# A graph layer on one Trainium2 core: blocks of 90 destinations through a ring of five

**Trace summary.** One profiled execution on the slowest core, in us unless ns is written; L12 is line 12 of the kernel. 1 busy time (PEld: TensorE's weight loads), 2 busy tenths in 40 slices (PEclk: granted clock), 3 DMA queues, 4 the chain that ended last, 5 costly groups with the idle time before them and its releaser, 6 DMA issues.

```text
span 1090.9 us, 17531 instructions
## 1 busy us (share of the span) xinstructions
PE 908.7 (83%) x7339; PEld 581.8 (53%) x7340; DVE 504.1 (46%) x951; ACT 306.9 (28%) x598; POOL 40.8 (4%) x46
## 2 busy tenths in 40 slices
PE   0370898888958898988897899998799999599997
PEld 0260868686855768686353455554455554344444
DVE  5779969697765969695045201213301122500001
ACT  2662525252531525252233101112211111400000
POOL 2542000000000000000000000000000000000000
PEclk9965999999988999999699899999799999699999
DMA  6540375766728475764930134332052406346862
GB/s 164 160 113 19 79 309 127 274 181 223 214 59 332 103 308 130 272 177 184 382 118 1 64 148 180 138 127 106 1 212 106 165 1 265 158 192 257 342 266 59
DMA packets 134328, 183.21 MB, mean 168 GB/s; under 512 B 108526, under 2 KB 119247, under 8 KB 122594
## 3 DMA queue, kind: packets, MB, share of 16 engines
q1 hardware_dynamic: 129672, 175.67, 45.8%
q0 software_dynamic: 1008, 3.54, 1.1%
q10 hardware_dynamic: 3562, 2.80, 1.0%
HBM read 117.16 MB, written 64.83 MB: 167 GB/s over the span
## 4 chain that ended last, share of the span: by engine, by line
PE 59%; DVE 27%; issue 6%; ACT 3%; ACTq 2%; DVEq 1%; SPq 1%; DMA 0%
PE psum L1233 19%; PE psum L1316 12%; PE psum L1211 9%; DVE area L843 6%; DVE area L840 4%; DVE area L838 4%; PE psum L1256 3%; PE psum L1257 3%; DVE area L850 2%; DVE sumE L863 2%; PE psum L1246 2%; PE psum L1247 2%; PE psum L1248 2%; PE psum L1260 1%; PE psum L1259 1%
## 5 line engine op out<-in xcount | busy, mean ns | idle before, releaser
L1139 PE MATMUL psum<-area 128*128 128x150 bf16 x1050 | 162.0, 233 | 74.9 <-DVE area L843 61.7
L1233 PE MATMUL psum<-area,hp 128*128 128x450 f16 x1050 | 208.8, 360 | 5.3 <-DVE hp L1049 5.3
L1233 PEld LDWEIGHTS psum<-area,hp 128*128 128x128 bf16 x1050 | 103.8, 99 | 110.7 <-issue 12.5
L1140 PE MATMUL psum<-area 128*128 128x75 bf16 x1050 | 156.9, 200 | 0.0
L1141 PE MATMUL psum<-area 128*128 128x75 bf16 x1050 | 156.4, 197 | 0.0
L1139 PEld LDWEIGHTS psum<-area 128*128 128x128 bf16 x1050 | 102.1, 97 | 88.6 <-ACT area L629 29.5
L1316 PE MATMUL psum<-area,firstAgg 128*128 128x450 f32 x350 | 135.8, 549 | 6.2 <-ACT firstAgg L585 6.2
L843 DVE TENSOR_TENSOR area<-area 128x2280 bf16<-128x2280 bf16 x105 | 140.4, 1337 | 0.0
L627 ACT ACTIVATE area<-psum 128x450 f16<-128x450 f32 x175 | 96.8, 553 | 148.7 <-PE psum L1141 147.9
L1013 DVE SCALAR_TENSOR_TENSOR area<-psum,bgate,area 128x450 f32<-128x450 f32 x21 | 14.4, 685 | 209.1 <-ACT area L660 209.1
L1316 PEld LDWEIGHTS psum<-area,firstAgg 128*128 128x128 f32 x350 | 66.8, 191 | 74.2 <-issue 71.7
(11 more groups left out here) (193 smaller groups left out, 775.7 us busy)
## 6 DMA issues: line engine op xcount, KB each, us to landing
w_dram<-area SPq DMA_DIRECT2D x35, 1125.0 KB, 15.6
area<-c_dram SPq DMA_DIRECT2D x14, 2812.5 KB, 9.6
area<-w_dram SPq DMA_DIRECT2D x7, 5625.0 KB, 16.2
x_all<-in_edge_attr SPq DMA_DIRECT2D x196, 128.0 KB, 3.0
c_dram<-area SPq DMA_DIRECT2D x7, 2812.5 KB, 9.5
rec_dram<-area SPq DMA_DIRECT2D x1, 2240.0 KB, 9.2
out<-x_all SPq DMA_DIRECT2D x6, 256.0 KB
area<-in_dst SPq DMA_DIRECT2D x2, 384.0 KB
```

The source lines that it names most:

```text
L1139: nc.tensor.matmul(ps, lo, K[:, 0:2, :], start=True, stop=False)
L1140: nc.tensor.matmul(ps[:, 1, :], lo, K[:, 2, :], start=False, stop=False)
L1233: last = nc.tensor.matmul(psP[J % 2][:, 0:HALF], hp[q][:, s, :], strmC[n % 3][:, s, :], start=s == 0 and q == 0, stop=s == HI - 1 and q == 2)
```

**Starting point.**

| what | value |
|---|---|
| median of three runs | 1093.72 us |
| profiled execution, its own time | 1093.11 us |
| its span in the trace | 1090.9 us |
| busy: TensorE matmul, VectorE, ScalarE, GpSimd | 908.7, 504.1, 306.9, 40.8 us |
| first one-hot operation of a batch on VectorE (L838) | 67.20 us |
| first window on TensorE (L1139) | 73.11 us |
| first products (L1211) begin | 144.86, 202.96, 260.89, 331.01, 390.41, 448.47, 506.79 us |
| first degree matmul (L1220), end of the edge stage | 521.80 us |

**Task.**

```python
h = relu(layernorm(x))
for k in range(3):
    msg = concat(h[dst], h[src], e, cond) @ U_W[k].T + U_b[k]
    agg = segment_sum(msg, dst, 3125)
    h = gru_cell(agg, h, Wih[k], Whh[k], bih[k], bhh[k])
x = x + h
h = relu(layernorm(x))
w = norm * exp(-(relu(lam) + 1e-4) * dt)
out = x + segment_sum(h[src] * w[:, None], dst, 3125)
```

**Change tried.** A block of 30 windows (90 destinations) takes the place of the turn. stageC and stageW become rings of five blocks, each with its own semaphores for stores. TensorE makes the first product of block b-2 in three parts of 8, 8 and 9 source tiles, one behind each batch of block b; its result has 90 columns. ScalarE copies the product of block b-3 after the first pair of block b, and issues the store of C; SyncE issues the store of W. Edge features are summed per 30 destinations: 1152 edges are loaded from a start read from a table, with their destinations as a second transfer; the one-hot is the stationary operand, so the sums of three times 30 destinations lie along the partitions of one PSUM tile, are copied by ScalarE, transposed by TensorE and copied to a fixed place of sumE. A sum whose edges don't fit in 1152 is made anew at the end. The group tables of the preparation are gone, the rows of the other tables lie in sumE, two subtractions of the node features move from GpSimd to VectorE, and the rare path is entered per block. The reads of C in the rounds take five blocks at a time.

```diff
+BRING = 5
+BBAT = BW // EB
+BPAIR = BW // PAIR
+
+SD = EB * WD
 SW = 32
+EPB = BD // SD
+NSUP = ND // SD
+EJ = 9
+EC = EJ * P
+ERING = 5
...
+CUTS = (0, 8, 16, 25)
...
-        stageC = take(HI * HALF // 2, f16).rearrange("p (s d) -> p s d", s=HI)
+        stageC = take(BRING * HI * BD // 2, f16).rearrange("p (b s d) -> p b s d", b=BRING, s=HI)
         atW = at
-        stageW = take(HBLK * HI * BD).rearrange("p (b s d) -> p b s d", b=HBLK, s=HI)
...
+        stageW = take(BRING * HI * BD).rearrange("p (b s d) -> p b s d", b=BRING, s=HI)
+        ehot = [take(EPB * EJ * SW).rearrange("p (q i c) -> p q i c", q=EPB, i=EJ) for _ in range(2)]
...
-            def load_slot(k):
-                wait(sp, e_used, k - ERING + 1)
...
+            def load_sums(j):
+                e0 = sp.value_load(eStart[0:1, j:j + 1], min_val=0, max_val=E - EC)
+                sp.dma_start(ebuf[:, j % ERING, :, 0:FE],
+                             edge_attr[bass.ds(e0, EC), :].rearrange("(p i) f -> p i f", i=EJ)
+                             ).then_inc(e_in[j % ERING], 16)
+
+            def load_dst(b):
+                for q in range(EPB):
+                    e0 = sp.value_load(eStart[0:1, b * EPB + q:b * EPB + q + 1], min_val=0, max_val=E - EC)
+                    sp.dma_start(edst[:, b % 2, q, :],
+                                 dst[bass.ds(e0, EC)].rearrange("(p i) -> p i", i=EJ)).then_inc(edst_in[b % 2], 16)
...
+            def store_w(b):
+                sp.wait_ge(win_out, (b + 1) * BPAIR)
+                sp.wait_ge(turn_ready, b + 1)
+                sp.dma_start(w_dram[b, :, :], stageW[:, b % BRING, :, :].rearrange("p s d -> p (s d)")
+                             ).then_inc(w_stored[b % BRING], 16)
...
+            sp.wait_ge(starts_out, 1)
+            load_dst(0)
+            for j in range(EPB):
+                load_sums(j)
+            load_dst(1)
+            for j in range(EPB, ERING):
+                load_sums(j)
+            for b in range(NBLK):
+                sp.wait_ge(e_used, b + 1)
+                for j in range(b * EPB + ERING, (b + 1) * EPB + ERING):
+                    if j < NSUP:
+                        load_sums(j)
+                if b + 2 < NBLK:
+                    load_dst(b + 2)
+                if b == 1:
+                    sp.wait_ge(tables_ready, 1)
+                if b >= 1:
+                    further_edges(b - 1)
+                    store_w(b - 1)
...
-            nc.gpsimd.tensor_tensor(h0, h0, hp[0][:, :, :], ALU.subtract).then_inc(rest_ready, 1)
-            pool.wait_ge(rest_ready, 1)
-            pool.wait_ge(h2_ready, 1)
-            nc.gpsimd.tensor_tensor(hp[2][:, :, :], h0, hp[1][:, :, :], ALU.subtract).then_inc(hp_ready, 1)
...
+                    wait(act, c_stored[r], 16 * (b // BRING))
+                    wait(act, w_stored[r], 16 * (b // BRING))
+                    wait(act, first_done, b - BRING + 1)
...
+            def sum_out(b):
+                act.wait_ge(e_used, b + 1)
+                wait(act, e_turned, b)
+                nc.scalar.copy(eT, psE[b % 2][0:EPB * SW, 0:EA]).then_inc(e_copied, 1)
+
+            def sum_turned(b):
+                act.wait_ge(e_turned, b + 1)
+                if b == 0:
+                    act.wait_ge(tables_ready, 1)
+                nc.scalar.copy(sumE[0:EA, b * BD:(b + 1) * BD].rearrange("p (q c) -> p q c", q=EPB),
+                               psET[b % 2].rearrange("p (q c) -> p q c", q=EPB)[:, :, 0:SD]).then_inc(e_out, 1)
+
+            def first_copy(b):
+                act.wait_ge(first_done, b + 1)
+                nc.scalar.activation(firstAgg[:, b * BD:(b + 1) * BD], psFirst[:, 0:BD], ACT.Copy,
+                                     scale=2.0).then_inc(first_out, 1)
+
+            def store_c(b):
+                act.wait_ge(turn_ready, b + 1)
+                act.wait_ge(win_out, (b + 1) * BPAIR)
+                act.dma_start(c_dram[b, :, :], stageC[:, b % BRING, :, :].rearrange("p s d -> p (s d)")
+                              ).then_inc(c_stored[b % BRING], 16)
+
+            for b in range(NBLK):
+                for n in range(BPAIR):
+                    pair_out(b, n)
+                    if n == 0:
+                        if b >= 2:
+                            sum_turned(b - 2)
+                        if b >= 3:
+                            first_copy(b - 3)
+                    if n == 1 and b >= 2:
+                        store_c(b - 2)
+                    if n == 2:
+                        sum_out(b)
+                    if b == 0 and n == 1:
+                        nc.scalar.copy(hp[0][:, :, :], h0).then_inc(h1_ready, 1)
+                    if b == 1 and n == 1:
                         act.wait_ge(rest_ready, 1)
                         nc.scalar.copy(hp[1][:, :, :], h0).then_inc(h2_ready, 1)
-                act.wait_ge(first_done, h + 1)
-                if h == 0:
-                    act.wait_ge(hp_ready, 1)
-                nc.scalar.activation(firstAgg[:, h * HALF:(h + 1) * HALF], psFirst[:, 0:HALF], ACT.Copy,
-                                     scale=2.0).then_inc(first_out, 1)
+            for b in range(NBLK - 2, NBLK):
+                sum_turned(b)
+                first_copy(b - 1)
+                store_c(b)
+            first_copy(NBLK - 1)
...
-            def slot_add(k):
-                d0 = read(dve, first_regs, grpFirst[0:1, k * SG:(k + 1) * SG], N - 1)
...
+            def sum_hot(b):
+                dve.wait_ge(edst_in[b % 2], EPB * 16 * (b // 2 + 1))
+                wait(dve, e_used, b - 1)
+                for q in range(EPB):
+                    where = edst[:, b % 2, q, :].rearrange("p (i o) -> p i o", o=1).broadcast_to([P, EJ, SW])
+                    last = nc.vector.scalar_tensor_tensor(ehot[b % 2][:, q], where, float(-(b * EPB + q) * SD),
+                                                          iotaE[:, :, :].broadcast_to([P, EJ, SW]), ALU.add,
+                                                          ALU.is_equal)
+                last.then_inc(ehot_ready, 1)
...
+            tables = row_tables()
+            next(tables)
+            for b in range(NBLK):
+                for i in range(BBAT):
+                    n = b * BBAT + i
+                    batch_hot(n)
+                    if i == 0:
+                        sum_hot(b)
+                    next(tables, None)
+                    if n == 2:
+                        dve.wait_ge(h1_ready, 1)
+                        nc.vector.tensor_tensor(h0, h0, hp[0][:, :, :], ALU.subtract).then_inc(rest_ready, 1)
+                    if n == 5:
+                        dve.wait_ge(h2_ready, 1)
+                        dve.wait_ge(rest_ready, 1)
+                        nc.vector.tensor_tensor(hp[2][:, :, :], h0, hp[1][:, :, :], ALU.subtract).then_inc(hp_ready, 1)
+                if b == 1:
+                    for _ in tables:
+                        pass
+                    dve.wait_ge(tables_ready, 1)
+                if b >= 1:
+                    further_edges(b - 1)
+                    dve.sem_inc(turn_ready, 1)
+            further_edges(NBLK - 1)
+            dve.sem_inc(turn_ready, 1)
+            sums_anew()
...
-            def slot(k):
-                r = k % ERING
-                pe.wait_ge(e_in[r], 16 * SG * (k // ERING + 1))
-                pe.wait_ge(ehot_ready, k + 1)
-                wait(pe, e_added, (k - 1) * SG)
-                for g in range(SG):
-                    for j in range(GJ):
-                        last = nc.tensor.matmul(psE[k % 2][0:EA, g * SW:(g + 1) * SW], ebuf[:, r, g, j, :],
-                                                ehot[k % 2][:, g * GJ + j, :], start=j == 0, stop=j == GJ - 1)
+                elif w % EB == EB - 1:
+                    last.then_inc(hot_used, 1)
+
+            def sums(b):
+                for q in range(EPB):
+                    j = b * EPB + q
+                    pe.wait_ge(e_in[j % ERING], 16 * (j // ERING + 1))
+                pe.wait_ge(ehot_ready, b + 1)
+                wait(pe, e_out, b - 1)
+                for i in range(EJ):
+                    for q in range(EPB):
+                        last = nc.tensor.matmul(psE[b % 2][q * SW:(q + 1) * SW, 0:EA], ehot[b % 2][:, q, i, :],
+                                                ebuf[:, (b * EPB + q) % ERING, i, :], start=i == 0, stop=i == EJ - 1)
                 last.then_inc(e_used, 1)
 
+            def turn_sums(b):
+                pe.wait_ge(e_copied, b + 1)
+                nc.tensor.transpose(psET[b % 2], eT, ident[0:EPB * SW, 0:EPB * SW]).then_inc(e_turned, 1)
+
+            def first_product(b, s0, s1):
+                if s0 == 0:
+                    pe.wait_ge(win_out, (b + 1) * BPAIR)
+                    pe.wait_ge(turn_ready, b + 1)
+                    if b == 0:
+                        pe.wait_ge(hp_ready, 1)
+                    wait(pe, first_out, b)
+                for s in range(s0, s1):
+                    for q in range(3):
```

(169 more changed lines are left out.)

406 lines of the change are left out of this document (144 added, 262 removed).

**After the run.** The kernel now needs 2.4% less time.

The changed kernel takes 1066.81 us (median of four runs, 1063.59 to 1068.29) beside 1094.45 us of the kernel before on the same chips: a ratio of 0.9758, 95% interval 0.9734 to 0.9783, or 27.6 us less. The profiled execution spans 1064.1 us.

The account below looks back on a forecast made before the run. The busier engine, TensorE at about 10.2 us a block, bounds the edge stage: 357 us for 35, plus 71, 20 and 8, so 67 us earlier; preparation perhaps 3 less; 1093.7 - 70 gives 1024 us, between 993 and 1055.

Parts of the forecast that it names:

- What is left is the busier engine of each block.: Edge stage: the busier of VectorE (9.3 us) and TensorE (about 10.2 us with waits) sets each block's time.
- The columns of TensorE: TensorE's work per block: windows 3.9 us, product matmuls 2.9, 27 sum matmuls at 59 ns 1.6; with transpose and waits 9.
- The wait for the first copy: In each block a product part waits for ScalarE to empty a pair and copy sums first; charged at 1.2 us.
- Start and rare path: Outside the ordinary blocks: start near 71 us, plus 20 us for row tables, two VectorE subtractions and a further-edge stall.
- The sum: Edge stage: 357 us for 35 blocks plus start, 20 us and tail; degree matmuls start near 455 us, 67 us earlier.
- the 8 us of tail: End of the edge stage: 8 us added to the blocks' time before the degree matmuls start.
- The way to the other side: Edge-stage transfers make sums wait for loads: 13.2 us a block, about 1112 us; held unlikely, slower given 0.05.

**Why the prediction was wrong.**

The forecast was 1024 us (993 to 1055); measured were 1066.8. The direction held, and the first product does run behind the batches of later blocks, but the gain was 27.6 us where 70 were forecast.

**The main cause of the outcome.** A block takes 11.2 us, where 10.2 were forecast and a fifth of a turn before took 11.6 (57.9 over 5), because TensorE's own queue holds a read that the sum put at nothing. Once per block TensorE reads two numbers from a table for the rare path (windows with over 128 edges). From the start of a block's transpose to the start of the next block's first window, where the read lies, 1.09 us pass on average; without the read it is 0.10. The block then adds up: 9.0 us is the shortest interval seen when neither this read nor the wait for the first copy is there, that wait adds 1.0, the read 1.0, and a lower granted clock 0.2 (in four of the 31 blocks it was at the lower level, 1.2 GHz, for 3.4 us; these took 12.5 us on average, the others 11.0). With TensorE's reading left to one block and nothing else changed the kernel took 1054.3 us (ratio 0.9643, 0.9612 to 0.9674).

**The second limit.** That is 12 us less, and not the 31 of 31 blocks with 1.0 us each, because SyncE stands right behind: in the changed kernel it needs 10.5 us a block for six loads, whose addresses it reads from a table, and a store. The two are tied twice. TensorE's read is long where SyncE reads its table at the same time: it takes 1252 ns at the median, and 541 ns with constant starts of the loads (a kernel that leaves out the right place of the edges), which alone gave 1046.3 us (0.9603, 0.9579 to 0.9627). And once TensorE is quicker, the loads that SyncE issues late hold it up: with its reading left to one block, TensorE waited 16 us in 20 blocks for a batch that VectorE makes only after the destinations have come. With both waits of TensorE taken away (the reading, and the wait for the first copy by copying ahead of the first pair) and the destinations loaded a block earlier (1067.7 us by itself), but SyncE's table reads as they were, the kernel took 1064.4; with these edits and constant starts, 1016.3 us.

**"What is left is the busier engine of each block."** This is the step that failed. It weighed VectorE (9.3 us) against TensorE (10.2 us), counted register work for VectorE alone, where the same read on TensorE's queue costs 1.0 us a block, and left out SyncE, which does no arithmetic. The kernel before issued its 196 edge loads at constant addresses and came to the rare path seven times; the changed one issues 210 loads at addresses read at run time and comes to the rare path 35 times.

**The columns of TensorE.** Right for windows and product: windows (4.2 us), product parts (3.1), sums (1.2) and the transpose (0.3) take 8.8 us together, the 90-column matmuls 40 ns each as forecast. The sums come near their 1.6 us by luck. The 59 ns taken for a slot's matmul belong to a record, and a float32 matmul leaves two: a slot is 16 matmuls of 118 ns, and 27 of these would be 3.2 us. The new form of the sums, 44 ns a matmul, made up for that.

**The wait for the first copy.** Right in kind: a product waits until ScalarE has copied the one before, which it does after emptying a pair. It was forecast at 1.2 us, and measured at 0.84 us in 28 blocks between 110 and 460 us. Its worth was not 24 us: with the copy put ahead of the first pair the kernel took 1058.0 us, since the gaps around TensorE's read grew by 6 us and in ten blocks TensorE waited, 13 us together, for a batch held up by late destinations.

**Start and rare path.** The forecast gave 20 us to tables, subtractions and the rare path. The first two intervals take 20.7 and 16.6 us (16.9 us over 2 x 10.2), and the one with the rare path 27.7 us, 16.5 over an ordinary one: 33 us. Against that TensorE's first window starts at 60.3 us where the forecast had 71. These 10.7 us were not foreseen and hide part of the miss: from the first window to the degree matmuls the kernel won 13.0 us, the rest of its gain came from the preparation.

**The sum.** An ordinary interval is 1.0 us longer, 31 us in all; tables and rare path take 13 us more; 10.1 us ahead of the first sums and 14.3 from the start of the last ones to the degree matmuls are together 6 us more than the one block and the 8 us of tail that the forecast had for them; the start is 11 us earlier. So the degree matmuls begin at 496 us, 41 later than the forecast 455. The rounds and the last product stay, as forecast (569.1 and 568.1 us).

**The way to the other side.** Transfers that hold up the sums, at 13.2 us a block, did not happen in the changed kernel: none of its sums waits for a load. (The 1112 us named for that is a slip of the sum: 35 blocks of 3.0 us more than forecast are 105 us, so 1129.) They do hold up the sums once TensorE is made quicker: with its two waits away, the sums waited 43.7 us for loads, because these were issued late. The Trainium skill, Trainium Kernel Development and Optimization, section Key Constraints, says that all issuing queues share the same 16 DMA engines, and that spreading issue over engines saves only the sequencer's issue time. No run here spreads it, but that time is the scarce thing: the same bytes took 48 us less when SyncE had less to do for each of them. The Trainium skill, Perfetto Trace Analysis, section DMA Instruction — HWDGE, has the issuing queue held until all descriptors of a transfer are made; the trace agrees in kind, with 559 ns at the median (542 to 2412) for the issue of a load of 1152 pieces and 343 for one of 128.

**What stays open.** Why the three edits together (TensorE reading once, the copy ahead of the first pair, the destinations a block earlier: 1064.4 us) are slower than TensorE reading once by itself (1054.3 us), when each of the two others costs nothing or gains alone. SyncE hardly waits in either and sets the pace in both, and its part of a block is longer with the three edits, 11.5 us against 10.8 at the median; its table reads for the edge loads have a median of 399 ns with the three edits and 297 ns with the one. What makes them longer was not tried. Nor is the mechanism of a long read shown: TensorE's goes with SyncE's table reads and not with its issues, but SyncE's reads get long beside no other read too (with TensorE reading once 59 of 152 took over 0.5 us, where the shortest take 0.27).

**What to carry to other kernels.**

When a stage is cut into finer blocks, cost the queues too: for every engine, also those that only issue transfers, add up issues, table reads and branches per block, and hold that against the busiest engine's block. A long wait in the profile isn't yet a price: 73 us of VectorE's waiting for destinations vanished without a microsecond gained, since VectorE was ahead. Nor does that clear it for good: once TensorE was quicker, the same wait held TensorE up for 13 to 16 us. And where two limits stand close together, take both away in one run before giving either a value.

**What the runs showed of the hardware that was not expected.**

- The reading of the two numbers of a span on TensorE's queue takes 532 ns at best and 1252 at the median (2543 at most) in the changed kernel, and 541 at the median when SyncE reads no table for its transfers; VectorE's reading of the same row stays at 528. Of 30 reads on TensorE in the changed kernel (110 to 460 us) the 28 that overlap a table read by SyncE for its loads take 1.25 us at the median, the two others 0.55; with the copy ahead of the first pair 24 overlap (1.73 us) and seven don't (0.54).
- Twenty-seven matmuls of 65 float32 columns, each with a stationary operand of 32 columns, three groups of destinations in turn on different columns of the array, take 1.20 us, 44 ns each; the 16 of a slot before, with 65 stationary and 32 moving columns, took 118 ns each (each matmul is two records). The Trainium skill, TensorEngine Tiling (Array Packing), section The Solution, describes such narrow tiles as independent. The trace fits that: in one block's sums the records of three groups start 4 to 11 ns apart and the next three about 40 ns later; that they ran side by side wasn't tested.
- In the kernel with TensorE's two waits gone and SyncE's reads in place, TensorE stood idle for 4.7 us up to 183.7 us, waiting for edges. Its granted clock was 1.00 of full speed at 176 to 180 us, 0.55 at 180 to 184 us, so nearly all of that at the lower level (1.2 GHz), 0.59 in the four microseconds behind, and 1.00 after that; the sums that followed the wait took 2.17 us, where at full speed they take 1.23.
